# A two-layer edge network: the outer loops over the tiles are opened with a hint on their closing branch

### What does this kernel compute?

```python
def _L0_gnn_ref(x, edge_index, edge_weight, W1, b1, W2, b2):
    src, dst = (edge_index[0], edge_index[1])
    msg = edge_weight[:, None] * x[src]
    agg = jax.ops.segment_sum(msg, dst, num_segments=N)
    out = (1.0 + EPS) * x + agg
    h = jax.nn.relu(out @ W1 + b1)
    return h @ W2 + b2

def _L1_gnn_ref(h, edge_index, edge_weight, edge_attr, lin1_w, nn_w1, nn_b1, nn_w2, nn_b2, lin2_w, lin2_b):
    h1 = h @ lin1_w.T
    c = 0.5 * (jnp.cos(edge_weight * jnp.pi / CUTOFF) + 1.0)
    x = jax.nn.softplus(edge_attr @ nn_w1.T + nn_b1) - LOG2
    W = (jax.nn.softplus(x @ nn_w2.T + nn_b2) - LOG2) * c[:, None]
    msg = W * h1[edge_index[1]]
    agg = jax.ops.segment_sum(msg, edge_index[0], num_segments=n_nodes)
    h2 = h1 + agg
    return h2 @ lin2_w.T + lin2_b

edge_index = jnp.stack([src, dst])
x = _layernorm(x + _L0_gnn_ref(x, edge_index, ...), axis=-1)
x = _layernorm(x + _L1_gnn_ref(x, edge_index, ...), axis=-1)
```

### What does the change do?

```diff
+def placed_loop(nc, engine, end):
+
+    return nc.Fori(0, end, engines=bass.OrderedEngineSet([engine.engine]), hint_back_edge=True)
...
-                        with pool.Fori(0, T) as t:
+                        with placed_loop(nc, pool, T) as t:
                             windows = jobs.windows()
                             with pool.Fori(0, windows):
...
-            with pe.Fori(0, T) as t:
+            with placed_loop(nc, pe, T) as t:
                 windows = jobs.windows()
                 with pe.Fori(0, windows):
```

More of the change, by code:

```diff
@@ L296, in _ @@
                         jobs = TileTable(sp, "sp0", nwin)
-                        with sp.Fori(0, T) as t:
+                        with placed_loop(nc, sp, T) as t:
                             windows = jobs.windows()
@@ L313, in _ @@
                         jobs = TileTable(act, "act0", nwin)
-                        with act.Fori(0, T) as t:
+                        with placed_loop(nc, act, T) as t:
                             windows = jobs.windows()
@@ L375, in _ @@
                         jobs = TileTable(dve, "dve0", nwin, base)
-                        with dve.Fori(0, T) as t:
+                        with placed_loop(nc, dve, T) as t:
                             here = dve.snap(t * SUB, min_val=0, max_val=(T - 1) * SUB)
```

### What did one profiled run look like?

One profiled execution on the slowest core, in us unless ns is written; L12 is line 12 of the kernel. 1 busy time (PEld: TensorE's weight loads), 2 busy tenths in 40 slices (PEclk: granted clock), 3 DMA queues, 4 the chain that ended last, 5 costly groups with the idle time before them and its releaser, 6 DMA issues. The chain is left out here.

```text
span 10500.7 us, 196334 instructions
## 1 busy us (share of the span) xinstructions
PE 7483.6 (71%) x29136; PEld 5017.2 (48%) x29137; DVE 5190.7 (49%) x18908; ACT 3567.1 (34%) x8394; POOL 8172.8 (78%) x6526
## 2 busy tenths in 40 slices
PE   3444444444444444788998898988899999989986
PEld 2333333333333333555555555555555555555554
DVE  4444444444444444644444444444444444444445
ACT  1000000000000000555555555555555555555554
POOL 5777777777777777388888888888888888888884
PEclk9999999999999999876666666666666666666665
DMA  4333333333333333666666666666666666666666
GB/s 124 83 83 82 83 82 82 83 82 82 81 83 82 82 82 80 155 91 91 91 91 91 91 91 91 92 92 91 92 91 91 92 91 91 91 92 91 91 91 182
DMA packets 1182634, 971.52 MB, mean 93 GB/s; under 512 B 241267, under 2 KB 1057378, under 8 KB 1182112
## 3 DMA queue, kind: packets, MB, share of 16 engines
q0 software_dynamic: 571696, 430.37, 31.4%
q1 hardware_dynamic: 557096, 515.53, 18.9%
q10 hardware_dynamic: 53832, 25.53, 1.0%
HBM read 706.92 MB, written 263.74 MB: 92 GB/s over the span
## 5 line engine op out<-in xcount | busy, mean ns | idle before, releaser
L996 POOL DMA_INDIRECT sum_table<-rows,sidx x3232 | 5019.0, 1553 | 1131.0 <-issue 745.7
L342 POOL DMA_INDIRECT xg<-x_rows,gidx x3224 | 3119.3, 968 | 1053.1 <-issue 781.8
L365 PE MATMUL bank<-onehot,xg 128*128 128x64 f32 x6448 | 1890.2, 438 | 2298.3 <-DMA xg<-x_rows,gidx 1233.4
L365 PEld LDWEIGHTS bank<-onehot,xg 128*128 128x128 f32 x6448 | 1526.5, 320 | 2661.4 <-DMA xg<-x_rows,gidx 1180.6
L859 PE MATMUL bank<-filt,same 128*128 128x128 f32 x6464 | 1392.0, 385 | 593.2 <-DVE filt L1045 592.3
L859 PEld LDWEIGHTS bank<-filt,same 128*128 128x128 f32 x6464 | 1250.0, 288 | 662.9 <-DVE filt L1045 558.6
L324 ACT ACTIVATE gidx<-srcf 128x4 int32 x806 | 165.5, 205 | 3946.0 <-DMA xg<-x_rows,gidx 3941.7
L850 PE MATMUL bank<-w_nn2T,hid 128*128 128x128 f32 x6456 | 1378.0, 380 | 0.0
L830 PE MATMUL bank<-attr,nn 51*128 51x512 f32 x1612 | 1352.9, 932 | 5.4 <-DMA attr<-attr_cols 5.4
L850 PEld LDWEIGHTS bank<-w_nn2T,hid 128*128 128x128 f32 x6456 | 1174.0, 273 | 283.8 <-issue 283.8
L1042 DVE SCALAR_TENSOR_TENSOR filt<-bank,soft 128x512 f32<-128x512 f32 x807 | 556.4, 689 | 1492.6 <-ACT soft L904 1488.3
(11 more groups left out here) (119 smaller groups left out, 4680.4 us busy)
## 6 DMA issues: line engine op xcount, KB each, us to landing
srcb<-src SPq DMA_DIRECT2D x1612, 128.0 KB
dstb<-dst SPq DMA_DIRECT2D x806, 128.0 KB
attr<-attr_cols SPq DMA_DIRECT2D x806, 102.0 KB
sum_table<-rows,sidx POOLq DMA_INDIRECT x3232
xg<-x_rows,gidx POOLq DMA_INDIRECT x3224, 3.3
h1w<-h_parts SPq DMA_DIRECT2D x806, 32.0 KB
f_tab<-sum_table SPq DMA_DIRECT2D x100, 256.0 KB, 3.9
sum_table<-zero ACTq DMA_DIRECT2D x1209, 16.5 KB
```

The costliest lines, as they stand in the source:

```text
L342: pool.indirect_dma_start(xg[s][:, :], None, x_rows, bass.IndirectOffsetOnAxis(ap=gidx[s // HALF][:, s % HALF:s % HALF + 1], axis=0),).the ...
L365: nc.tensor.matmul(bank[h][:, 0:WIN], xg[s][:, :], onehot[h][:, s % HALF, :], start=(s % HALF == 0), stop=(s % HALF == HALF - 1)).then_inc ...
L996: pool.indirect_dma_start(tabs[s], bass.IndirectOffsetOnAxis(ap=sidx[h][:, s:s + 1], axis=0), rows[h][:, s * P:s * P + P], None, compute_o ...
```

### How fast was the old version?

| what | value |
|---|---|
| median of 3 runs | 10498.68 us |
| profiled execution, own time | 10502.56 us |
| its span | 10500.7 us, 196334 instructions |
| TensorE matmul busy | 7483.6 us (71%), 29136 instructions |
| VectorE busy | 5190.7 us (49%), 18908 |
| ScalarE busy | 3567.1 us (34%), 8394 |
| GpSimd busy | 8172.8 us (78%), 6526 |

### Did it help?

The edit hardly moved the run time (+0.38%).

The kernel with the hints takes 10536.47 us (median, 10532.97 to 10545.41) against 10498.01 us before; the ratio is 1.0038 with a 95% interval of 1.0027 to 1.0049. It is slower by 38 us. The profiled execution took 10531.71 us, the quickest of all, and its span is 10530.1 us against 10500.7 us, so the two traces have 29.4 of the 38 us to explain. It has 200364 instructions against 196334, and the 4030 more are the hints, 10 loops x 403 turns.

What follows compares the result with a forecast made beforehand. GpSimd was taken to pace both loops, 6005 us of scatters plus 4088 us of gathers, 10093 of 10500.7 us, the rest outside the loops. The hint's effect summed to 0 us; predicted 10496 us, range 10465 to 10525.

Steps and rivals of the forecast that it cites:

- What bounds the kernel: Both changed loops: GpSimd sets the pace, second-loop scatters 6005 us plus first-loop gathers 4088 us, 10093 of 10500.7 us.
- the second loop, 3232 scatters of 1.553 us with gaps of 0.305 us, doesn't move: Second loop: 3232 x (1.553 + 0.305) gives 6005 us, which the hint can't shorten.
- the hint hides on GpSimd as the branch does: GpSimd's loops: one more instruction a turn hides as the branch does, behind a running scatter of 1.553 us.
- the hint can shorten the 0.55 us at the top of VectorE's turn: VectorE's turn of about 10 us: the hint can shorten 0.55 us of idle at its top.
- time is taken from waiting engines alone, so that the sum is 0 us,: VectorE, TensorE, ScalarE and SyncE have slack, so the hint shortens only their waiting; the sum is 0 us.
- a loose term: First loop's gathers: 0.028 us x 3224 = 90 us of excess over the shortest, which can move either way.
- towards faster (10454 us): First loop's gathers: half the 90 us excess would go, giving 10454 us; chance of faster by over 0.2% 0.17.
- The strongest way to slower: GpSimd's loops: the hint shows at 0.05 us in 806 turns, costing 40 us; chance of over 0.2% slower 0.10.

### Why was the prediction wrong?

The prediction was no change, 10496 us with 10525 us as its upper end; the kernel took 10536 us, 0.38% more.

**The main cause.** In each turn of the first loop VectorE builds the one-hot matrices and then runs eight equality operations, which compare the tile's source numbers with each other under a triangle mask (`eq<-srcb,srcf,tri` in the trace, one every 273 ns). The hint in VectorE's loop takes a pause of 116 ns out of the middle of this turn. VectorE isn't what the loop waits for, so nothing is gained. But its equality operations now start 2141 ns and not 2258 ns behind its one-hot operations, and the gathers that GpSimd issues meanwhile start at a worse place against them. A gather that starts less than 75 ns or more than 215 ns after the start of one of these operations takes its 942 ns; one that starts in between takes longer, by 119 ns at 100 ns and by 39 ns at 180 ns. Before, 58% of the gathers that start among these operations started there, with the change 88% and earlier in the stretch, and the gathers of the loop went from 3119.3 to 3148.2 us of busy time: 28.9 of the 29.4 us by which the profiled span grew. With the hint on VectorE alone, the kernel took 1.0037 of the time before, against 1.0038 for the whole change. With that hint and the equality operations' mask read from PSUM in place of SBUF, what the gathers take over 942 ns each, those at the one-hot operations left out, fell from 72.7 to 9.8 us in the sum and the kernel took 0.9980 of the time before.

So the cost arises where VectorE reads two SBUF tiles while GpSimd works on a gather. The Trainium skill, "SBUF — State Buffer", section "Who interferes with whom", says that a VectorE instruction with two SBUF inputs contends with a GpSimd instruction that reads SBUF; the traces agree. The same page of the Trainium skill, section "Summary: rules for kernel authors", says that the second of the two to issue is blocked until the first finishes. The traces agree that a gather that starts in the stretch ends as if it had been held until about 220 ns behind the operation's start, and that VectorE's next operation can be held in its turn (in 74 cases after the change, with the mask in PSUM in none). They don't show a block for a whole instruction: no gather among these operations of 346 ns lost more than 144 ns, and at some phases it lost nothing; the measurement decides.

**What bounds the kernel** was right: GpSimd paces both loops. It was right, too, that the second loop, 3232 scatters of 1.553 us with gaps of 0.305 us, doesn't move: 5019.0 us busy before, 5018.6 us after. There VectorE's large operations read at most one SBUF tile each.

**That the hint hides on GpSimd as the branch does** was right: with the hint in GpSimd's loop of the first stage alone the ratio was 0.9998 (0.9988 to 1.0007).

**That the hint can shorten the 0.55 us at the top of VectorE's turn** was wrong. It grew from 0.540 to 0.587 us. What the hint shortened is a pause inside the body, seen as the wait ahead of the first operation behind the one-hot ones: 0.482 us before, 0.365 us after.

**That time is taken from waiting engines alone, so that the sum is 0 us,** is the step that failed. The prediction named a loose term, 90 us of gather time over the shortest, which depends on what runs beside the gathers. It then set the term's shift to zero in the sum, and worked out a price for it only towards faster (10454 us). It grew by 29 us in the profiled run, nearly all of the 29.4 us by which the span grew. The unit was known, 0.94 against 1.00 us; what it hung on, the phase of VectorE's operations, would have been found by laying the start of each stretched gather against the VectorE operation that ran with it.

**The strongest way to slower** gave 10540 us, near the measured time, by luck and from a wrong cause: 0.05 us in each turn of GpSimd. Neither loop's gaps grew, and the hint alone on GpSimd cost nothing.

**What stays open.** Why the hint takes the pause out of VectorE's body isn't shown. It does so at the top of the turn and late in it (there the kernel took 1.0048 of the time before), and a plain instruction in its place, on all five engines, leaves the pause and the time nearly as they were (the wait is 0.459 us, the ratio 1.0001). With the hint and a pause put back into VectorE's body the ratio was 1.0014 and not 1: this pause was 71 ns too long, and the gathers at the last four equality operations still lost 33.7 us, against 23.0 us before. The phase rule is read from the traces; which part of a gather reads SBUF, and when, isn't shown.

### What carries over to other kernels?

Where one engine paces a loop at a fixed beat, a change to an engine with slack isn't free: look for what the pacing engine shares with it, and for a spread in the pacing instruction's duration (0.94 to 1.22 us here), which can be a sign of it. A spread that depends on phase can move either way with 0.1 us of shift elsewhere, so it belongs into the sum of a forecast, priced in both directions. The better repair is to take the contention away: with one of the equality operations' two SBUF inputs moved to PSUM, the gathers beside them no longer depend on the phase, and the kernel was 0.2% faster than before instead of 0.4% slower. The gathers beside the one-hot operations, which still read two SBUF tiles, kept 57.9 us over their shortest time.

### What was unexpected of the hardware?

- The stretching is a sawtooth with the 273 ns spacing of VectorE's operations: nothing for a gather that starts up to 75 ns behind an operation's start, then 119 ns at 100 ns, falling by about 1 ns for each ns to 2 ns at 215 ns. The same curve fits all the kernels whose equality operations read two SBUF tiles; with one of the two in PSUM it is flat.
- A branch hint made a stretch in the middle of VectorE's loop body earlier by 116 ns, and with the hint first in the turn the idle time at the top grew by 47 ns. With the hint late in the turn that idle time was 0.518 us, less than the 0.540 us before, and the pause in the body was gone all the same.
- More time at the top of VectorE's turn did nothing as such: with the plain instruction it took 0.666 us instead of 0.540 us, at a ratio of 1.0001.
